# Row buffers of the leaf blocks from two to four, and the order of VectorE's work in the last attention

## The edit

The row buffers `xb` and their semaphores become four. The sync engine asks for the first four pairs of blocks, and then, for each pair g, issues the store of g ahead of the request for g + 4. In the attention VectorE's order within a tile becomes: the weighing of tile t - 1 into x, the copy of tile t's transposed probabilities, the maxima of tile t + 1.

```diff
--- before.py
+++ after.py
@@ -374,7 +374,7 @@
         blk_sum = cut(NBLK)
         f_slot = cut(NT)
         f_slots = [cut(NT, U32) for _ in range(3)]
-        xb = [cut(2 * D).rearrange("p (s n) -> p s n", s=2) for _ in range(2)]
+        xb = [cut(2 * D).rearrange("p (s n) -> p s n", s=2) for _ in range(4)]
         xb_t = [cut(KD * P).rearrange("p (k n) -> p k n", k=KD) for _ in range(2)]
         wb1 = [cut(KD * P).rearrange("p (k n) -> p k n", k=KD) for _ in range(3)]
         wb2 = [cut(ROWW) for _ in range(3)]
@@ -438,7 +438,7 @@
             "tp", "dt", "h", "hev", "y", "yev", "b2", "st0", "st1", "xadd")}
         m.update({f"get{i}": sem(f"moe_get{i}") for i in range(4)})
         f = {n: sem("fff_" + n) for n in (
-            "nodes", "nd", "oh", "cum", "cumrd", "xs", "xl", "tab0", "tab1", "in0", "in1", "turn", "xt", "bw", "hm", "hr",
+            "nodes", "nd", "oh", "cum", "cumrd", "xs", "xl", "tab0", "tab1", "in0", "in1", "in2", "in3", "turn", "xt", "bw", "hm", "hr",
             "om", "oc", "b1", "b1in", "st0", "st1", "one", "kturn", "kcopy", "qturn", "qcopy", "sc", "mx", "ex",
             "ptp", "ptev", "ptev_v", "o", "oev")}
         for i in range(3):
@@ -778,11 +778,11 @@
                 def turn(b):
                     i, r = divmod(b, NBLK)
                     g = i * 16 + r // 2
-                    pe.wait_ge(f[f"in{g % 2}"], 16 * (g // 2 + 1))
+                    pe.wait_ge(f[f"in{g % 4}"], 16 * (g // 4 + 1))
                     if b >= 2:
                         pe.wait_ge(f["xt"], b - 1)
                     for k in range(KD):
-                        mm = pe.transpose(ps[:, b % 2, k * P:(k + 1) * P], xb[g % 2][:, r % 2, k * P:(k + 1) * P],
+                        mm = pe.transpose(ps[:, b % 2, k * P:(k + 1) * P], xb[g % 4][:, r % 2, k * P:(k + 1) * P],
                                           ident[:, :])
                     mm.then_inc(f["turn"], 1)
 
@@ -1483,15 +1483,15 @@
                 dve.wait_ge(s_xback, 16 * B + 16)
                 maxima(0)
                 for t in range(NT):
-                    if t + 1 < NT:
-                        maxima(t + 1)
+                    if t:
+                        weigh(t - 1)
                     dve.wait_ge(f["ptp"], t + 1)
                     if t >= 2:
                         dve.wait_ge(f["o"], t - 1)
                     dve.tensor_copy(f_pt[t % 2][:, 4:8, :], ps[:, 5, :].rearrange("p (k n) -> p k n", n=P))\
                        .then_inc(f["ptev_v"], 1)
-                    if t:
-                        weigh(t - 1)
+                    if t + 1 < NT:
+                        maxima(t + 1)
                 weigh(NT - 1)
 
             def weigh(t):
@@ -1810,23 +1810,23 @@
                         i, r = divmod(g, 16)
                         if r == 0:
                             sp.wait_ge(f[f"put{i}"], 16 * NT)
-                        if g >= 2:
-                            sp.wait_ge(f["turn"], (g - 2) // 16 * NBLK + min(2 * ((g - 2) % 16) + 2, NBLK))
+                        if g >= 4:
+                            sp.wait_ge(f["turn"], (g - 4) // 16 * NBLK + min(2 * ((g - 4) % 16) + 2, NBLK))
                         k = min(2, NBLK - 2 * r)
-                        sp.dma_start(xb[g % 2][:, 0:k, :],
+                        sp.dma_start(xb[g % 4][:, 0:k, :],
                                      leaf_in[i][2 * r * P:(2 * r + k) * P, :].rearrange("(s p) n -> p s n", p=P))\
-                          .then_inc(f[f"in{g % 2}"], 16)
-
-                    rows_in(0)
-                    rows_in(1)
+                          .then_inc(f[f"in{g % 4}"], 16)
+
+                    for g in range(4):
+                        rows_in(g)
                     for g in range(48):
                         i, r = divmod(g, 16)
-                        if g + 2 < 48:
-                            rows_in(g + 2)
                         k = min(2, NBLK - 2 * r)
                         sp.wait_ge(f["oc"], i * NBLK + 2 * r + k)
                         sp.dma_start(leaf_out[i][2 * r * P:(2 * r + k) * P, :].rearrange("(s p) n -> p s n", p=P),
                                      ob[g % 2][:, 0:k, :]).then_inc(f[f"st{g % 2}"], 16)
+                        if g + 4 < 48:
+                            rows_in(g + 4)
                         if g == 15:
                             sp.wait_ge(f["bw"], 2 * NBLK)
                             tree_weights(2)
```

## The computation

```python
def _fff(x, node_w, node_b, w1, b1, w2, b2):
    cur = jnp.zeros((N,), jnp.int32)
    for _ in range(DEPTH):                      # DEPTH = 4
        score = jnp.einsum('nd,nd->n', xf, node_w[cur]) + node_b[cur]
        cur = 2 * cur + 1 + (score >= 0).astype(jnp.int32)
    leaf = cur - N_NODES
    sel = jax.nn.one_hot(leaf, N_LEAVES, dtype=xf.dtype)      # 16 leaves
    hidden_all = jax.nn.relu(jnp.einsum('nd,ldh->lnh', xf, w1) + b1[:, None, :])
    hidden = hidden_all * sel.T[:, :, None]                   # width 64
    out = jnp.einsum('lnh,lho->no', hidden, w2) + sel @ b2
    return out.reshape(Bx, Sx, D)
q, k, v = _fff(x, q_...), _fff(x, k_...), _fff(x, v_...)
attn = jax.nn.softmax(jnp.einsum('bqd,bkd->bqk', q, k) / 16, axis=-1)
return jnp.einsum('bqk,bkd->bqd', attn, v)
```

## Where the time went without the edit

| | before |
|---|---|
| median of 3 runs | 1962.05 us |
| lowest and highest | 1956.47 and 1977.89 us |
| the profiled execution | 1966.22 us |
| its span in the profile | 1964.1 us |
| mean granted TensorE clock | 0.891 |
| busy: PE, VectorE (DVE), ScalarE (ACT), GpSimd (POOL) | 77%, 60%, 45%, 14% |
| the chain that ended last: PE, VectorE, DMA, issue | 49%, 24%, 10%, 9% |

### One profiled run, no edit

How to read it: one execution, slowest core, us unless ns; L and a number is a source line. 1 busy time by engine, 2 the same in 40 slices (tenths; PEclk the granted TensorE clock), 3 DMA queues, 4 the chain that set the end, 5 groups by cost and what they waited for, 6 DMA issues and landing times.

```text
span 1964.1 us, 23521 instructions
## 1 busy us (share of the span) xinstructions
PE 1517.6 (77%) x8319; PEld 823.9 (42%) x8319; DVE 1180.1 (60%) x2202; ACT 880.4 (45%) x1309; POOL 279.1 (14%) x346
## 2 busy tenths in 40 slices
PE   1799999998269739946799999999688736676887
PEld 1243333334233538833343333334334624563555
DVE  7399899984954711027779899984565633442222
ACT  1317777776126202212227777775344124452221
POOL 3001111000001030035200010000010073233000
PEclk7899999999678959977779999999779669898999
DMA  4832455200073034512902222200780656652000
GB/s 151 189 80 67 112 135 119 34 1 1 22 160 53 29 124 141 164 54 77 212 1 34 34 34 33 34 2 1 181 158 2 174 193 195 188 176 90 11 11 22
DMA packets 126979, 171.89 MB, mean 88 GB/s; under 512 B 22903, under 2 KB 92523, under 8 KB 126736
## 3 DMA queue, kind: packets, MB, share of 16 engines
q1 hardware_dynamic: 111440, 138.60, 30.2%
q0 software_dynamic: 15424, 31.80, 5.1%
HBM read 100.73 MB, written 69.29 MB: 87 GB/s over the span
## 4 chain that ended last, share of the span: by engine, by line
PE 49%; DVE 24%; DMA 10%; issue 9%; ACT 4%; POOL 2%; SPq 2%; ACTq 0%; POOLq 0%; DVEq 0%
PE ps L627 13%; DVE arena L1153 12%; PE ps L574 9%; DMA arena<-leaf_in 5%; PE ps L649 4%; PE ps L865 3%; PE ps L749 3%; PE ps L760 3%; PE ps L844 3%; PE ps L586 2%; ACT arena L974 2%; PE ps L494 2%; PE ps L795 1%; PE ps L803 1%; DVE x L1283 1%
## 5 line engine op out<-in xcount | busy, mean ns | idle before, releaser
L1153 DVE TENSOR_REDUCE arena<-ps 128x2 f32<-128x1024 f32 (+2 forms) x800 | 675.3, 886 | 124.8 <-PE ps L574 68.3
L974 ACT ACTIVATE arena<-ps 128x1024 f32<-128x1024 f32 (+1 forms) x576 | 559.0, 1023 | 284.7 <-PE ps L649 282.6
L574 PE MATMUL ps<-k_stack,q_stack 48*128 48x512 f32 x1024 | 314.4, 487 | 67.5 <-DVE arena L1153 40.5
L627 PE MATMUL ps<-arena 128*32 128x512 f32 x2304 | 317.0, 623 | 4.0 <-ACT norm L966 2.5
L574 PEld LDWEIGHTS ps<-k_stack,q_stack 48*128 48x128 f32 x1024 | 127.8, 188 | 366.8 <-DVE arena L1153 313.6
L649 PE MATMUL ps<-q_stack,k_stack 50*128 50x512 f32 x1024 | 254.3, 435 | 5.4 <-ACT arena L974 2.5
L1580 POOL DMA_DIRECT2D q_stack<-arena x128 | 66.0, 522 | 729.7 <-DVEq L1182 706.4
L649 PEld LDWEIGHTS ps<-q_stack,k_stack 50*128 50x128 f32 x1024 | 128.7, 190 | 50.6 <-ACT arena L974 31.6
L494 PE MATMUL ps<-ident,norm 128*128 128x128 f32 x192 | 45.1, 405 | 108.5 <-DVE norm L1093 108.1
L785 PE MATMUL ps<-ident,arena 128*128 128x128 f32 x186 | 41.0, 307 | 82.0 <-DMA arena<-leaf_in 76.6
L1478 DVE TENSOR_REDUCE arena<-ps 128x1 f32<-128x1024 f32 x16 | 19.6, 1224 | 129.2 <-PE ps L844 129.2
(11 more groups left out here) (225 smaller groups left out, 2081.2 us busy)
## 6 DMA issues: line engine op xcount, KB each, us to landing
arena<-in_moe_w SPq DMA_DIRECT2D x16, 1024.0 KB, 7.9
q_stack<-q_parts SPq DMA_DIRECT2D x192, 64.0 KB, 5.6
k_stack<-k_parts SPq DMA_DIRECT2D x96, 128.0 KB, 6.3
leaf_in<-arena POOLq DMA_DIRECT2D x3, 4096.0 KB, 17.0
arena<-q_parts SPq DMA_DIRECT2D x96, 128.0 KB, 4.9
arena<-leaf_in SPq DMA_DIRECT2D x45, 256.0 KB, 3.4
leaf_out<-arena SPq DMA_DIRECT2D x45, 256.0 KB, 2.3
q_parts<-arena SPq DMA_DIRECT2D x16, 512.0 KB, 9.1
```

What stands on the lines that cost most here:

```text
L574: mm = pe.matmul(ps[:, bank + c - first, :], queries(a, gi, j, False, qc * CH + qt * P, P), keys(a, gi, j, False, kc * CH, CH), start=True ...
L627: mm = pe.matmul(ps[32 * j:32 * j + 32, 4, :], va[:, t, h * VW:h * VW + 32], probs[n % 2][:, j, :], start=(kt == 0), stop=(kt == a.ktiles ...
L974: act.activation(probs[n % 2][0:a.krows, 2 * pr:2 * pr + 2, :], ps[0:a.krows, 2 * pr:2 * pr + 2, :], ACT.Exp, scale=scale)\
L1153: dve.tensor_reduce(dst, src, AX.X, ALU.max).then_inc(s["mfree"], 1)
```

## On the chip

New time over old: 0.9637, so faster.

| | before | after |
|---|---|---|
| median | 1967.22 us (4 runs) | 1893.83 us (4 runs) |
| lowest and highest | 1956.47 and 1977.89 us | 1889.37 and 1906.32 us |
| the profiled execution, its span | 1966.22 us, 1964.1 us | 1889.37 us, 1887.6 us |
| mean granted TensorE clock | 0.891 | 0.897 |
| ratio after / before | | 0.9637, 95% interval 0.9563 to 0.9711 |

A forecast was written before the change was run, and what follows sets the result against it. Two stretches of the last sublayer were taken to set the end: PE waiting for rows in the leaf blocks and for VectorE's late copy in the attention. 1962 - 28 - 50 = 1884 us, range 1862 to 1914.

The forecast's parts named there:

- the leaf blocks' term: Leaf blocks of the last sublayer: requests sent earlier bring 184 us down to 134, a gain of 50 us.
- the attention's: Last attention: the copy ahead of the maxima takes back 28 us of PE's idle time before the value products.
- two pairs of blocks earlier: Leaf blocks: a row request goes out about two pairs earlier and has some 4 blocks to land.
- 4.5 us for a load to land: Leaf blocks: 4.5 us for a row request, against landings of 3.1 us median and 19.1 at worst.
- TensorE idles 1.95 us a tile: Last attention: PE idles 1.95 us before the value products; VectorE's 0.69 us copy stands behind maxima that wait for scores.
- a tile of about 8.2 us: Last attention: maxima and exponential hide under the value products, so a tile falls from 10.18 to about 8.2 us.
- 28 of the 30.3 us of idle time: Last attention: of PE's 30.3 us idle before the value products, 28 are taken back.
- 1.2 us for each of 93 blocks: Leaf blocks: 1.2 us a block in place of 1.98, 112 us for all 93.
- 22 us had been set aside: Leaf blocks: 22 us added to the 112 for cold clock, the weights and contention, making 134.
- the burst of weights: Leaf blocks: store landings remain with two buffers, above all behind the weights; these share the 22 us allowance.
- The way to the slower side: Store landings near 7 us make the leaf stretch 211 us; lower clock eats attention's gain: 1989 us; slower by over 1%: 0.01.

## Review

### Why the prediction was right, and where its terms were off

The change puts four buffers in place of two for the rows of the leaf blocks and lets VectorE copy the transposed probabilities ahead of the next tile's maxima. Forecast was a gain of 78 us, 50 from the leaf blocks and 28 from the attention. Measured: 1893.83 against 1967.22 us, a gain of 73 us, ratio 0.9637 (0.9563 to 0.9711); by the trace 39 us from the leaf blocks and 33 from the attention. The sum came out close in part by luck: the leaf blocks' term was 11 us too large and the attention's 5 us too small. The leaf stretch is the time from the first transposes of the sorted rows to the landing of the last store, 93 blocks of 128 rows.

**The main cause, part one: rows requested with more lead.** Before, TensorE stood idle inside the leaf stretch for rows in 30 waits, 48.1 us in all: a request went out 2.4 us in the median before TensorE had nothing else left to do, and its load took 3.1 us to land. With four buffers that lead is 4.6 us and 10.8 us of such waits remain; the stretch fell from 184.4 to 145.3 us. That it is the lead, and neither the number of buffers as such nor the store's new place, two runs show: with three buffers and the store first, where the lead is again 2.4 us, the stretch took 179.7 us; with four buffers and the request first, where it is 7.4 us, it took 146.8 us. The forecast said that a request would go out two pairs of blocks earlier; it is one pair, as the place behind the store takes back one of the two. Its 4.5 us for a load to land were right all the same. The 39 us add up, to within 0.2, as follows: TensorE waits 37.3 us less for rows and 5.3 less for ScalarE ahead of its transposes, and does the same 776 matmuls in 122.0 us in place of 128.1, at a granted clock of 0.95 against 0.91; it waits 9.8 us more before the blocks' first product, of which below. With the row part alone the kernel took 1935.43 us, against 1968.62 before. The Trainium skill, page "DMA: Bandwidth & Descriptors", section "Rules for kernel authors", advises to issue a DMA early and to wait on its semaphore late, so that its fixed setup cost overlaps with compute. The trace agrees, with landings that even grew from 3.1 to 3.4 us median while the waits for them fell away.

**Part two: the copy that stood behind the maxima.** The forecast said that TensorE idles 1.95 us a tile because VectorE's copy (0.69 us) waits behind the maxima of scores that aren't ready. So it was: with that order alone changed, the idle time before the value products fell from 30.3 to 0.8 us, the attention from 172.4 to 140.5 us, and the kernel took 1940.38 us against 1968.62.

**Mis-sized: the attention.** Forecast was a tile of about 8.2 us and 28 of the 30.3 us of idle time; measured were 8.00 us, and 15 x (10.18 - 8.00) = 33 us is the stretch's gain. Nothing had to be held back, and the idle figure itself is low by 0.23 us a tile: the 16 matmuls of a tile's value products count 3.70 us in the chain after an idle time, and 3.47 in an unbroken run.

**Mis-sized: the block.** Forecast was 1.2 us for each of 93 blocks, read from the few blocks that followed each other after 1.15 us between two waits for rows. That was the wrong sample: during such a wait the trace before shows ScalarE copying the next block's weights (at 1681.28 us, while TensorE waited until 1683.31), and the blocks behind the wait ran on that stock. Without the waits, blocks of about 1.17 us take turns with blocks of 1.3 to 1.9 us, and the cadence is 1.33, 1.35 and 1.42 us a block in windows of the three trees, 1.37 over all three. ScalarE's 0.31 us copy of a block's first weights waits until the second product of the block three before has freed its buffer. In no block did it begin less than 0.67 us after that product's end; the chain that ended last shows ScalarE's reading of the leaf's number (line L1014) in between. The copy of the second weights (0.40 us) follows, and TensorE's next product waits for both: its weight loads stood still there for 18.9 us in 42 short waits where it had been 1.2 in 4. With the 0.40 us copy left out, so that later blocks used stale weights, the block took 0.12 us less, 1.23 in place of 1.35 us in the second tree and 1.30 in place of 1.42 in the third. So ScalarE's work holds up the block in part; the 0.67 us were left in place in every run. 93 x (1.37 - 1.2) = 16 us, more than the 11 us that the leaf gain fell short of its forecast; for the rest, where 22 us had been set aside, 145.3 - 93 x 1.37 = 18 us remain.

**Right: the burst of weights.** The forecast named the load of the third tree's weights as what stays. It does: 2.1 MB are issued by the sync engine ahead of rows and of stores, and at that point TensorE waited 9.3 us for rows and, at the same time, VectorE 9.6 us for a store, since only two buffers hold results. Without that load, the third tree taking the first tree's weights, the stretch took 135.5 us, 9.8 less; the totals don't resolve this, 1897.87 against 1893.83 us with intervals of one per cent to either side.

**The way to the slower side.** It was that crowded queues would stretch the landings of stores to 7 us and that the granted clock would fall. Both stayed away: stores land in 2.8 us (2.7 before), and the mean granted clock is 0.897 (0.891). Over the leaf stretch alone the granted clock even rose, from 0.91 to 0.95. But the DMA engines did get busier: their mean busy share over that stretch rose from 0.62 to 0.77. The Trainium skill, page "DMA: Bandwidth & Descriptors", section "Issuing engines are not separate DMA queues", says that transfers issued from different engines run on the same DMA engines and interleave. The trace agrees in so far as the sync engine's loads and stores (0.60) and GpSimd's scatters and gathers (0.17) make up the same 0.77. And when ScalarE was given less to do, the waits for rows inside the stretch grew from 10.8 to 18.8 us and those for stores from 15.5 to 30.7 us, and the stretch took 143.4 us, no clear gain over 145.3.

### What to carry to other kernels

Measure the lead of a request as the work that the waiting engine still has between the request's issue and its use, not in buffers, and compare it with the landing at the cadence that the loop will have once the waits are gone: here 2.4 us against 3.1 us left 48 us of waits in 184, and 4.6 us left 11 in 145. Count from the moment at which the request really goes out, behind the copy and the store that stand ahead of it in order. Take that cadence from the engines' loop of dependences, not from the short runs between two waits, in which some engine lives on work done ahead. And where an in-order engine has one instruction that is ready and one whose input comes later, the ready one goes first: 0.69 us of copying in the wrong place cost 2.18 us a tile.

### What the hardware showed that was not expected

Issuing a transfer can itself take long. The sync engine's issues of row loads and stores take 0.47 and 0.36 us in the median, but behind the burst of weights one load took 5.2 us to issue (four buffers, request first) and one store 4.99 us (less copying on ScalarE); in the changed kernel the longest was 1.4 us. That it is owed to what stands ahead is a guess from its place; no run isolates it. The two lines, the first a summary (min/median/max in ns):

```profile
L1816 SPq DMA_DIRECT2D arena<-leaf_in x48: 359/470/5224, 1593.2 to 1730.2; - x48
```

```profile
1668.99 4.99 SPq L1827 DMA_DIRECT2D leaf_out<-arena  x1
```

In that time the sync engine issues nothing else: with less copying on ScalarE the next request for rows went out at 1674.02 us, right behind. Also, the same code ahead of the changed part ran at different granted clocks: from 860 to 1200 us it was 0.88 in the changed kernel's execution, whose leaf stretch began at 1595.5 us, 0.87 in that of the kernel before (1599.6 us), and 0.83 in those without the third weights, with the attention's part alone and with three buffers, whose stretches began at 1605.2, 1605.8 and 1604.4 us. With less copying on ScalarE it was 0.83 as well, and 0.93 in place of 0.98 from 50 to 500 us, and the stretch began at 1618.0 us.
